# First score stage: two pairs of groups as one VectorE operation each, and two mask planes formed by GpSimd

## The edit

Groups 0 and 1, and groups 2 and 3, each become one `hidden` and one `logits` operation over two neighbouring banks; group 2 starts 64 columns into its bank, so that its columns and those of group 3 are contiguous. The store of the row sums moves ahead of the first `logits`. The `logits` of group 2 moves behind the one-hots `("ort", 0)`. VectorE keeps the first mask plane; GpSimd forms the second and third, behind the gather of the next block.

```diff
@@ -199,6 +199,8 @@
         yv_at = OHW // 4
         yv = [extra[:, yv_at + k * 512:yv_at + (k + 1) * 512] for k in range(3)]
         assert yv_at + 3 * 512 <= TS
+        yv_pair = extra[:, yv_at:yv_at + 960]
+        yv_one = extra[:, yv_at + 960:yv_at + 960 + 448]
         plb = sb("plb", [P, NPL * C], BF16)
         xg = sb("xg", [P, XT * C])
         ixb = sb("ixb", [P, XT], I32)
@@ -252,7 +254,8 @@
         s_or32 = extra[:, yv_at + 512:yv_at + 512 + XS * P]
         s_m4 = sb("s_m4", [P, XS, NPL + 1])
 
-        banks = [ctx.enter_context(nc.psum_tensor(f"bank{i}", [P, 512], F32)) for i in range(8)]
+        bank_all = ctx.enter_context(nc.psum_tensor("bank", [P, 8 * 512], F32))
+        banks = [bank_all[:, i * 512:(i + 1) * 512] for i in range(8)]
         z_banks, sum_bank = banks[0:7], banks[7]
 
         sorted_d = nc.dram_tensor("sorted_keys", [NF // C, C], F32, kind="Internal").ap()
@@ -413,7 +416,8 @@
 
         def bank_of(g, first):
 
-            return z_banks[SHARES.get(g, g) if first else g]
+            bank = SHARES.get(g, g) if first else g
+            return z_banks[bank][:, C:] if first and bank == 2 else z_banks[bank]
 
         def turn_to(j):
             return sum_bank[:, P:P + 3 * P] if j % 2 else z_banks[NG - 1][:, 0:4 * P]
@@ -711,13 +715,23 @@
                     wait_alone(pool, ix_ready, t + 1)
                 gather(xg[:, k * C:(k + 1) * C], table_d, ixb[:, k:k + 1], xg_in)
 
+            def lower_masks(n):
+                wait_alone(pool, mask_steps, value(pool, n * 3 + 2))
+                nc.gpsimd.tensor_tensor(mk[:, :, 1], mk[:, :, 0], mk_upper[:, :, 0], ALU.subtract).then_inc(mask_steps, 1)
+                wait_alone(pool, mask_steps, value(pool, n * 3 + 3))
+                nc.gpsimd.tensor_tensor(mk[:, :, 2], mk[:, :, 1], mk_upper[:, :, 1], ALU.subtract).then_inc(mk_ready, 1)
+
             def gathers_for_edges(layer, first):
                 def block_of_rows(t, n, R, late):
                     for k in range(XT):
                         gather_extra(t, k, q_d)
+                    if first and late:
+                        lower_masks(value(pool, n - 1))
                     if not late and not first:
                         nc.gpsimd.tensor_tensor(total[:], total[:], x_cur[:], ALU.add).then_inc(total_added, 1)
                 over_rows(pool, layer * (2 * NB), layer * NB, block_of_rows)
+                if first:
+                    lower_masks(NB - 1)
 
             def low_planes(t0, layer):
 
@@ -1686,6 +1700,8 @@
                     ms.wait(dve)
                     v.tensor_scalar(mask_all[:, bass.ds(R * TT, TT)], st_m[:], 0.0, 1.0, ALU.max, ALU.min)
                     ms.done(v.tensor_scalar(mk[:, :, 0], st_m[:], 0.0, 1.0, ALU.max, ALU.min))
+                    if first:
+                        return
                     ms.wait(dve)
                     ms.done(v.tensor_tensor(mk[:, :, 1], mk[:, :, 0], mk_upper[:, :, 0], ALU.subtract))
                     ms.wait(dve)
@@ -1714,6 +1730,37 @@
                     wait_alone(dve, z_used, t * NG + g + 1 + NG)
                     v.tensor_reduce(lg[:, k0:k1], tiles(yv[g % 3][:, 0:(k1 - k0) * C]), AX_X, ALU.add).then_inc(lg_done, 1)
 
+                def hidden_pair(R, g):
+                    n = len(GROUPS[g] + GROUPS[g + 1])
+                    wait_alone(dve, lg_done, R * NG + (g + NG))
+                    wait_alone(dve, z_ps, R * NG + g + 2 + NG)
+                    at = g * 512 + (C if g else 0)
+                    v.scalar_tensor_tensor(tiles(yv_pair[:, 0:n * C]), tiles(bank_all[:, at:at + n * C]), 0.0,
+                                           a2w[:].unsqueeze(1).to_broadcast([P, n, C]), ALU.max, ALU.mult).then_inc(z_used, 2)
+
+                def logits_pair(R, g):
+                    k0, k1 = CUTS[g], CUTS[g + 2]
+                    wait_alone(dve, z_used, R * NG + g + 2 + NG)
+                    v.tensor_reduce(lg[:, k0:k1], tiles(yv_pair[:, 0:(k1 - k0) * C]), AX_X, ALU.add).then_inc(lg_done, 2)
+
+                def hidden_one(R, g, to):
+                    w = len(GROUPS[g]) * C
+                    wait_alone(dve, lg_done, R * NG + (g if to is yv_one else 4) + NG)
+                    wait_alone(dve, z_ps, R * NG + g + 1 + NG)
+                    if g == NG - 1:
+                        wait_alone(dve, xg_in, R * (16 * XT) + 16 * XT)
+                        at = bank_of(g, first)[:, w - XT * C:w]
+                        v.tensor_tensor(at, at, xg[:], ALU.add).then_inc(xg_added, 1)
+                        wait_alone(dve, xg_added, R + 1)
+                    v.scalar_tensor_tensor(tiles(to[:, 0:w]), tiles(bank_of(g, first)[:, 0:w]), 0.0,
+                                           a2w[:].unsqueeze(1).to_broadcast([P, w // C, C]),
+                                           ALU.max, ALU.mult).then_inc(z_used, 1)
+
+                def logits_one(R, g, given):
+                    k0, k1 = CUTS[g], CUTS[g + 1]
+                    wait_alone(dve, z_used, R * NG + g + 1 + NG)
+                    v.tensor_reduce(lg[:, k0:k1], tiles(given[:, 0:(k1 - k0) * C]), AX_X, ALU.add).then_inc(lg_done, 1)
+
                 def make(kind, R, used):
 
                     if used is not None:
@@ -1748,25 +1795,21 @@
 
                     if late:
                         masks(value(dve, R - 1), value(dve, R - 1))
-                    hidden(R, R, 0)
-                    hidden(R, R, 1)
-                    logits(R, 0)
-                    logits(R, 1)
+                    hidden_pair(R, 0)
                     if late:
                         sums(value(dve, R - 1), value(dve, R - 1))
+                    logits_pair(R, 0)
                     next_oct(0)
                     next_oct(1)
-                    hidden(R, R, 2)
-                    hidden(R, R, 3)
-                    logits(R, 2)
+                    hidden_pair(R, 2)
                     next_ort(0)
-                    hidden(R, R, 4)
-                    logits(R, 3)
-                    logits(R, 4)
-                    hidden(R, R, 5)
-                    hidden(R, R, 6)
-                    logits(R, 5)
-                    logits(R, 6)
+                    logits_pair(R, 2)
+                    hidden_one(R, 4, yv_one)
+                    hidden_one(R, 5, yv_pair[:, 0:448])
+                    logits_one(R, 4, yv_one)
+                    logits_one(R, 5, yv_pair[:, 0:448])
+                    hidden_one(R, 6, yv_pair[:, 448:896])
+                    logits_one(R, 6, yv_pair[:, 448:896])
                     next_ort(1)
                     next_oct(2)
 
```

## The program it belongs to

```python
f1 = relu(x[row] @ nb_W[l] + nb_b[l])
f2 = relu(x[col] @ self_W[l] + self_b[l])
h = relu(concatenate([f1, f2], axis=1) @ att1_W[l] + att1_b[l])
log_alpha = (h @ att2_W[l] + att2_b[l])[:, 0]
mask = clip(sigmoid(log_alpha) * (ZETA - GAMMA) + GAMMA, 0.0, 1.0)
rowsum = segment_sum(mask, row, num_segments=n) + 1e-06
d_inv_sqrt = clip(rowsum ** (-0.5), 0.0, 10.0)
vals = mask * d_inv_sqrt[row] * d_inv_sqrt[col]
x = segment_sum(vals[:, None] * x[col], row, num_segments=n)
```

## Baseline

| | |
|---|---|
| median of 3 runs | 9728.46 us |
| the profiled execution | 9734.98 us, span 9733.3 us, granted TensorE clock 0.907 |
| 1800 to 1900 us (first score stage) | of 100 us: PE 94.88, DVE 90.35, ACT 65.87, POOL 5.24; granted clock 0.90 |
| the whole span, GpSimd's TENSOR_TENSOR of 128x448 f32 (L740) | mean 950 ns |

### One profiled run, no edit

The page is one execution under the profiler, slowest core; times in us unless marked ns, Lnnn a source line. Parts: engine busy times, 40 slices in busy tenths (PEclk is TensorE's granted clock), DMA queues, the critical chain, the costliest instruction groups (busy, mean ns, idle before and its releaser), DMA issues. The chain is left out here.

```text
span 9733.3 us, 754656 instructions
## 1 busy us (share of the span) xinstructions
PE 7865.2 (81%) x306604; PEld 7523.1 (77%) x306604; DVE 7868.9 (81%) x13926; ACT 3111.2 (32%) x6110; POOL 3627.5 (37%) x4194
## 2 busy tenths in 40 slices
PE   0112239999997999989998899989999799959996
PEld 0012138888886999888997899879989799959995
DVE  9998169999997888877777788877777788878885
ACT  0010026666665444410001344320000344424442
POOL 0001510000001888510000788710000588848882
PEclk9755568999898999999999999999999899979996
DMA  1000137777775666567776666567777566646662
GB/s 28 0 0 11 33 94 241 240 240 239 241 241 179 178 178 178 141 198 209 206 208 179 170 179 178 155 174 207 209 207 207 152 178 177 178 113 178 178 177 71
DMA packets 983353, 1593.44 MB, mean 164 GB/s; under 512 B 249463, under 2 KB 732603, under 8 KB 982879
## 3 DMA queue, kind: packets, MB, share of 16 engines
q1 hardware_dynamic: 954104, 1563.61, 55.0%
q0 software_dynamic: 29152, 28.55, 1.7%
HBM read 1308.71 MB, written 283.01 MB: 164 GB/s over the span
## 5 line engine op out<-in xcount | busy, mean ns | idle before, releaser
L1053 PE MATMUL bank<-tab,extra 128*64 128x64 bf16 x201684 | 3599.9, 197 | 469.3 <-DMA extra<-one_hots 229.7
L1053 PEld LDWEIGHTS bank<-tab,extra 128*64 128x64 fp8e4 x201684 | 3478.8, 113 | 582.7 <-issue 555.7
L740 POOL TENSOR_TENSOR planes<-planes 128x448 f32<-128x448 f32 (+1 forms) x2744 | 2598.4, 950 | 540.0 <-DVE planes L1835 471.5
L908 ACT CAST bank<-planes 128x448 f32<-128x448 bf16 (+1 forms) x2744 | 1471.7, 545 | 1848.9 <-DVE planes L1828 1848.9
L1828 DVE TENSOR_TENSOR planes<-bank,mask_all 128x448 f32<-128x448 f32 (+2 forms) x2744 | 1665.9, 619 | 331.1 <-PE bank L1053 247.7
L1835 DVE TENSOR_TENSOR planes<-planes,bank 128x448 f32<-128x448 f32 (+1 forms) x2744 | 1707.6, 622 | 220.3 <-ACT bank L908 125.6
L1180 PE MATMUL bank<-planes,extra 128*64 128x192 bf16 x39200 | 1840.5, 248 | 16.5 <-issue 4.3
L1180 PEld LDWEIGHTS bank<-planes,extra 128*64 128x64 fp8e4 x39200 | 1685.6, 108 | 61.4 <-issue 11.1
L670 POOL DMA_INDIRECT xg<-q_table,ixb x294 | 279.0, 949 | 3761.2 <-ACT ixb L838 2204.7
L1708 DVE SCALAR_TENSOR_TENSOR extra<-bank,a2w 128x448 f32<-128x448 f32 (+1 forms) x2058 | 1263.6, 629 | 449.6 <-PE bank L1076 412.3
L1076 PE MATMUL bank<-plb,extra 128*128 128x64 bf16 x44100 | 1520.5, 196 | 10.7 <-issue 3.1
(11 more groups left out here) (245 smaller groups left out, 4283.8 us busy)
## 6 DMA issues: line engine op xcount, KB each, us to landing
extra<-one_hots SPq DMA_DIRECT2D x1372, 352.0 KB, 3.1
extra<-one_hots SPq DMA_DIRECT2D x2156, 224.0 KB
extra<-one_hots SPq DMA_DIRECT2D x588, 208.0 KB
one_hots<-extra SPq DMA_DIRECT2D x490, 224.0 KB, 4.7
one_hots<-extra SPq DMA_DIRECT2D x294, 352.0 KB, 3.2
work<-slot_rows_cols SPq DMA_DIRECT2D x196, 352.0 KB, 4.9
work<-slot_rows_cols SPq DMA_DIRECT2D x294, 224.0 KB, 4.9
work<-slot_rows_cols SPq DMA_DIRECT2D x98, 208.0 KB
```

What stands on the lines that cost most here:

```text
L740: nc.gpsimd.tensor_tensor(tiles(yrl[:, 2, a * C:b * C]), tiles(yrl[:, 1, a * C:b * C]), upper[:, 1, a:b, :], ALU.subtract).then_inc(low_re ...
L908: nc.scalar.copy(tiles(z_banks[g][:, 0:(b - a) * C]), upper[:, 0, a:b, :]).then_inc(high_ps, 1)
L1053: mm = pe.matmul(bank[half * S:(half + 1) * S, i * C:(i + 1) * C], oct_[:, k * P + half * S:k * P + (half + 1) * S], tab[:, at:at + C], st ...
```

## Measured

Run time went up by 2.6%.

The changed kernel takes 9980.72 us (median of 4 runs, 9978.79 to 9988.67) against 9728.35 us before (median of 4), 252.4 us more; the ratio is 1.0262, with a 95% interval of 1.0249 to 1.0274. Outside the first score stage little moved: a later stretch has the same busy shares (3400 to 4300 us after, against 3150 to 4050 us before: TensorE 896.07 and 896.31 us of 900). Of the four runs with GpSimd's planes ahead of the gather, told further down, one took 22227.41 us and the others 9792.31 to 9794.93 us; 9793.84 us is the median of all four.

The account below looks back on a forecast made before the run. VectorE and TensorE were both taken as close to the bound. VectorE's saving alone was 0.85 us a turn (80 us), but the late planes' circle made 3 us more a turn, times 97 about 290 us: 10020 us, 9880 to 10100.

Parts of the forecast that it names:

- The chain of the planes: First score stage: mask planes stand behind the gather on GpSimd; two small operations, estimated 0.8 us, bring them to about 2006.1.
- The start of the row sums: TensorE in the first score stage: row sums start 2.8 us later, since they wait for the late mask planes.
- The size of a turn: Loop over blocks, first score stage: a turn of about 20 us, 3 us more, times 97 about 290 us.
- the slack which it named as the way to a faster kernel: TensorE has enough hidden slack to take up the late planes; time then about 9650 us; chance of faster 0.07.
- VectorE's early store: VectorE stores the row sums ahead of the first logits and waits too, with at most 1.1 us of work moved behind.
- The logits of group 2: VectorE's order: the moved logits no longer fill the wait ahead of the one-hots; no size of its own given.
- The saving of the pairs: VectorE: a pair of 448-column operations made one of 896 saves less than 0.1 us; four save about 0.25 us.
- The further 0.6 us a turn for the two mask operations taken off VectorE: VectorE loses two mask operations of about 0.26 us each turn, with their waits some 0.6 us.

## Looking back

### Why the prediction was right in its direction and mechanism, and where it missed

**The main cause.** The kernel is 252 us slower because GpSimd forms the second and third mask plane behind the gather of the next block, and TensorE stands still 3.24 us a turn ahead of the row sums until they are there (194.4 us in 60 turns). Two runs show it from both sides: with the planes put back on VectorE and all else of the change kept, the kernel took 9720.8 us (9722.59 before on the same chip); with nothing but the planes moved to GpSimd it took 9979.21 us. That it is the place in GpSimd's order more than the engine shows the run with GpSimd's two operations ahead of the gather: 9793.84 us, the last plane 0.86 us behind the first in place of 2.76 us. The 71 us that this run still loses were not separated.

**The chain of the planes.** The prediction read it off the kernel before: distances on ScalarE, then the copy of the indices, the gather, and two small operations, an estimated 0.8 us with their waits. They took 0.73 us (from the gather's end at 2011.10 to 2011.83). The start of the row sums was to be 2.8 us later. That sum sets the end of the new planes against the start of the old row sums, and so leaves out the 0.45 us that lie between planes and row sums in both kernels (2002.87 to 2003.32 before, 2011.83 to 2012.28 after). Against the start of the distances on ScalarE the row sums came 3.13 us later (1.66 us behind it before, 4.79 us after), and TensorE's wait came to 3.24 us. In the changed kernel the planes never start before the gather of 0.96 us has ended, although the first plane is ready at 2009.07. The Trainium skill, Perfetto Trace Analysis, section Tensor Engine Instruction (MATMUL, LD_WEIGHTS), states that GpSimd's queue, like those of VectorE and ScalarE, is strictly first in, first out; the trace agrees.

**The size of a turn.** A turn of the loop was put at about 20 us, 3 us more than before, and the loss at 290 us in all; that term was too large. The turn, as the mean spacing of the gathers, grew by 2.68 us (17.06 to 19.74), which makes 249 us over 93 turns. TensorE's ledger has the difference: per turn it is the share of busy time from 1600 to 2800 us times the turn. The two rows are that stretch before and after (its length, busy us of PE, PEld, DVE, ACT, POOL, granted clock, DMA share, GB/s).

```profile
1600.00:2800.00 1200.00, 1137.85 (x38242) 1049.08 (x38240) 1085.77 (x1829) 799.90 (x1408) 66.71 (x70) 0.90 0.74 240
1600.00:2800.00 1200.00, 998.05 (x33146) 941.52 (x33142) 902.51 (x1220) 688.78 (x1220) 91.49 (x181) 0.87 0.64 208
```

| kernel | turn, us | TensorE busy | idle | granted clock |
|---|---|---|---|---|
| before | 17.06 | 16.18 | 0.88 | 0.90 |
| changed | 19.74 | 16.41 | 3.32 | 0.87 |
| planes on VectorE, rest of the change kept | 17.08 | 15.49 | 1.59 | 0.94 |
| planes on GpSimd ahead of the gather | 17.83 | 16.02 | 1.81 | 0.90 |

The new wait is 3.24 us, but most of the old idle time went away: the wait of 0.45 us for the store of the row sums, since VectorE is now ready for that store as soon as the sums are, and some 0.35 us that the list of waits puts down to no single one. Idle time so rose by 2.44 us and busy time by 0.23 us. The prediction counted the new wait and not the old idle time that it swallows. That idle time is the slack which it named as the way to a faster kernel; it was there, but only some 0.8 us of it.

The prediction also had no term for TensorE's clock. From 1600 to 2800 us each of 69 turns of the kernel before has a short stretch at half the clock, two or three windows of 1 us at about 0.50. Of 60 turns of the changed kernel 27 have such a short one and take 19.12 us on average; 33 have one twice as long and take 20.20 us. With the short stretch of before the turn is so 2.05 us longer (19.12 against 17.07), and the rest of the 2.68 us goes with the longer slow stretches. That the sum came as near as 3 us is therefore in part luck: the delay was counted short, and the old idle time and the clock not at all.

**VectorE's early store.** The prediction counted it among the things that lengthen the turn, because VectorE waits in it (3.62 us a turn, 0.64 us before). This step was wrong: with the store put back behind the logits pair the kernel took 9979.83 us, and 9980.72 us with the store early. Part of VectorE's wait only moved on to the turned one-hots of TensorE (from 0.65 to 1.14 us a turn). VectorE's long wait is a symptom here: it waits for the engine that waits for the planes.

**The logits of group 2.** That their new place behind the one-hots no longer fills a wait was also counted in. No run moved them alone in the changed kernel. But the planes alone, in VectorE's old order and without pairs, already cost as much as the whole change (9979.21 us), so the pairs, the store and this place together add nothing there. The place counts once the planes are back on VectorE and the store is behind the first logits: there, moving the logits of groups 2 and 3 ahead of the one-hots again took the kernel from 9727.97 us (9725.51 before on the same chip) to 9698.74 us (9726.58 before on its chip), 0.28% under it.

**The saving of the pairs.** Four operations in place of eight were to save about 0.25 us a turn. With the planes on VectorE and the old places of the store and of those logits, the turn is 0.29 us shorter than before (16.77 against 17.06 us). That this is VectorE's saving is not shown. The order of groups 4 to 6 is still the new one in that kernel, and from 1600 to 2800 us its 50 turns with a short slow stretch, as every turn before has one, take 17.09 us on average, no less than the 17.07 us before; the gain lies in the 21 turns in which the clock does not fall, 15.88 us. In the changed kernel none of the saving is seen. The further 0.6 us a turn for the two mask operations taken off VectorE never showed either: with GpSimd's planes ahead of the gather the kernel took 9793.84 us, with the planes on VectorE 9720.8 us.

### What to carry to other kernels

Before work is handed to an idle engine, look at what stands ahead of it in that engine's order and what that in turn waits for: GpSimd was 5% busy in this stage, and the two operations of 0.28 us came 1.9 us later than they do ahead of the gather, because the gather, with a wait of its own, stood ahead of them. Work that another engine needs goes ahead of work that has time; and an operation that fills a wait is worth its place as long as the wait is there.

### What was not expected of the hardware

In each turn of the changed kernel from 1600 to 2800 us TensorE's granted clock falls to half for a while, and the turns in which it stays low for longer are the longer ones. In windows of 1 us the clock is 0.50 or 1.00, or between them where it changes. TensorE stood still (busy 0.00) at 2050 to 2052 and at 2070 to 2072 us, and in both turns the clock was 0.50 soon after the row sums had begun again. TensorE was then busy throughout (1.00 in each window), and the clock rose: in the first of these turns it was still low at 2059, in the second it was full again at 2077 (window, its length, busy us of PE, PEld, DVE, ACT, POOL, granted clock, DMA share, GB/s):

```profile
2056.00:2057.00 1.00, 1.00 (x20) 1.00 (x18) 1.00 (x1) 0.97 (x2) 0.00 (x0) 0.50 0.37 109
2057.00:2058.00 1.00, 1.00 (x17) 0.96 (x14) 1.00 (x2) 0.14 (x2) 0.00 (x0) 0.50 0.03 13
2058.00:2059.00 1.00, 1.00 (x35) 0.84 (x34) 1.00 (x2) 0.91 (x2) 0.00 (x0) 0.50 0.84 315
2059.00:2060.00 1.00, 1.00 (x28) 0.94 (x23) 0.16 (x1) 0.00 (x0) 0.00 (x0) 0.60 0.83 192
...
2075.00:2076.00 1.00, 1.00 (x21) 1.00 (x19) 1.00 (x2) 0.51 (x1) 0.00 (x0) 0.50 0.91 344
2076.00:2077.00 1.00, 1.00 (x19) 1.00 (x18) 1.00 (x1) 0.63 (x2) 0.00 (x0) 0.57 0.40 117
2077.00:2078.00 1.00, 1.00 (x33) 0.84 (x29) 1.00 (x2) 0.68 (x2) 0.00 (x0) 1.00 0.01 5
```

The Trainium skill, TensorE: Matmul & The Clock Gate, section What's actually happening, names two levels, 1.2 and 2.4 GHz, and says that recent activity decides between them. The trace agrees in the two levels, 0.50 and 1.00, and in that the clock fell after TensorE had stood still.

The turn with the long slow stretch takes 20.34 us (gathers at 2050.46 and 2070.80), the one with the short stretch 19.02 us (2070.80 to 2089.82): the same instructions, 1.3 us apart.

The clock also goes against the count of idle time. With the planes on VectorE and the rest of the change kept, TensorE is idle 1.59 us a turn, 0.71 us more than before, and yet the turn is as long as before: its mean granted clock is 0.94 and not 0.90, and its busy time 0.69 us less. Of its turns from 1600 to 2800 us 26 stay at the full clock and take 16.86 us on average; the other 44 have a short slow stretch and take 17.19 us. With the planes on GpSimd ahead of the gather it waits for the planes about as long (1.51 and 1.44 us), but at a clock of 0.90, and the turn is 0.75 us longer. These are readings of the traces; no run changed the clock alone.

```profile
1600.00:2800.00 1200.00, 1088.24 (x38276) 1016.86 (x38273) 1073.84 (x1550) 791.21 (x1406) 67.34 (x71) 0.94 0.74 240
```

The row above is the stretch from 1600 to 2800 us with the planes on VectorE, and the one below the same stretch with GpSimd's planes ahead of the gather; TensorE's busy time and the clock (third last) are the first and the third last figure behind the length.

```profile
1600.00:2800.00 1200.00, 1078.06 (x36618) 1008.40 (x36617) 995.00 (x1346) 760.11 (x1349) 102.19 (x201) 0.90 0.71 230
```
